# Reordering a fused gated-attention and feed-forward kernel: stages 1 and 2 software-pipelined, feed-forward tile laid out anew

## The diff under test

Stage 1: TensorE transposes tile t+1 at the head of tile t, and makes its W_qk product after the second of tile t's eight W_h chunks. The W_qk product and the small lin_k transpose move from PSUM tensor E0 to E1, so that the transposes have their banks alone. The normalized tile has three buffers, and the statistics run eight tiles ahead where they ran four ahead. Stage 2: the attention of tile tau stands ahead of the gate transposes and the W_o product of tile tau-1, and the transpose of the normalized result is that of tile tau-2; the similarities of the next group are formed one tile early. Stage 3: the xfm tile is stored by feature chunk, so that a matmul reads 512 elements in one run, and a load writes runs of 128 elements; the four loads of W2 are issued one after the other's end, and TensorE waits for each where it first needs it.

```diff
-    L = 4
+    L = 8
...
 # sync engine, stage 3
                 D["xfm"].issue(
                     sync,
-                    T["xfm3"][:, (Ti % 2) * 4 * DM + tt * DM:(Ti % 2) * 4 * DM + (tt + 1) * DM],
+                    bass.AP(T["xfm3"][:].tensor, (Ti % 2) * 4 * DM + tt * 128,
+                            [[2 * 4 * DM, 128], [512, DC], [1, 128]]),
                     xfm_sp[t, :, :])
...
 # gpsimd
         for g in range(4):
+            if g >= 1:
+                gp.wait_ge(S["sW2"], 16 * g)
             gp.dma_start(
...
 # TensorE, stage 1
+        p1_T(0)
+        p1_qk(0)
+        for t in range(NT):
+            p1_T(t + 1)
+            p1_hv(t, 0)
+            p1_hv(t, 1)
+            p1_qk(t + 1)
+            p1_hv(t, 2)
+            p1_hv(t, 3)
+            p1_linkT(t)
+            p1_hv(t, 4)
+            p1_hv(t, 5)
+            p1_linkv(t)
+            p1_hv(t, 6)
+            p1_hv(t, 7)
...
 # TensorE, stage 2
+        p2_sim(0, -1)
+        for tau in range(NT):
+            p2_quad(tau)
+            if tau % 2 == 0:
+                p2_sim(tau // 2 + 1, tau)
+            _emit_x2T(tn, tau - 2)
+            p2_gatedT(tau - 1) if tau >= 1 else None
+            if tau >= 1:
+                p2_Wo(tau - 1, tau)
...
 # TensorE, stage 3
-                              bass.AP(T["xfm3"][:].tensor,
-                                      (Ti % 2) * 4 * DM + dc * 128,
-                                      [[2 * 4 * DM, 128], [DM, 4], [1, 128]]),
+                              T["xfm3"][:, (Ti % 2) * 4 * DM + dc * 512:(Ti % 2) * 4 * DM + (dc + 1) * 512],
...
-            if Ti == 0:
-                tn.wait_ge(S["sW2"], 64)
...
+                        if Ti == 0 and tt == 0 and h == 0 and ci % 8 == 0:
+                            tn.wait_ge(S["sW2"], 16 * (ci // 8 + 1))
...
 # ScalarE, stage 1
+        p1_n0(0)
+        p1_n0(1)
+        p1_ev(0)
+        p1_qkev(0)
         for t in range(NT):
+            p1_hvev(t, 0)
+            p1_hvev(t, 1)
+            p1_ev(t + 1)
+            p1_n0(t + 2)
             u = t + L
             if u < NT:
                 stats_sq(u)
                 if u % 4 == 3:
                     sqrt_batch(u // 4)
...
+            p1_hvev(t, 2)
+            p1_hvev(t, 3)
+            p1_qkev(t + 1)
+            p1_hvev(t, 4)
+            p1_hvev(t, 5)
+            p1_hvev(t, 6)
+            p1_hvev(t, 7)
...
 # ScalarE, stage 2
+        p2_relu(0)
         for tau in range(NT):
             g = tau // 2
+            _emit_xfmev(sc, tau - 2)
             if tau % 2 == 0:
+                p2_relu(g + 1)
+            p2_gfmev(tau - 1)
             for k in (2 * tau + 3, 2 * tau + 4):
                 if k < 2 * NT:
                     load_gate_half(k)
+            p2_ln2(tau - 1)
...
 # VectorE, stage 2
+        p2_simb(0)
+        p2_attnT(0)
+        for tau in range(NT):
+            g = tau // 2
+            if tau % 2 == 0:
+                p2_gated(tau)
+                p2_simb(g + 1)
+            else:
+                p2_gated(tau)
+                p2_attnT(g + 1)
+            p2_pre2ln(tau - 1)
+        p2_pre2ln(NT - 1)
```

More of the change, by code:

```diff
@@ L359, in load_grp @@
         def load_grp(g):
-            D["qq2"].issue(sync, T["qq2"][:, (g % 2) * 256:(g % 2 + 1) * 256],
+            D["qq2"].issue(sync, T["qq2"][:, (g % 3) * 256:(g % 3 + 1) * 256],
                            ap2(qq_sp, 2 * g * 128 * 128, [[128, 128], [128 * 128, 2], [1, 128]]))
-            D["qk2"].issue(sync, T["qkk2"][:, (g % 2) * 256:(g % 2 + 1) * 256],
+            D["qk2"].issue(sync, T["qkk2"][:, (g % 3) * 256:(g % 3 + 1) * 256],
                            ap2(qkk_sp, 2 * g * 128 * 128, [[128, 128], [128 * 128, 2], [1, 128]]))
         def load_lq(u):
-            D["lq2"].issue(sync, T["lq2"][:, (u % 2) * 128:(u % 2 + 1) * 128],
+            D["lq2"].issue(sync, T["lq2"][:, (u % 3) * 128:(u % 3 + 1) * 128],
                            lq_sp[u, :, :])
-        for g in range(min(2, NG)):
+        for g in range(min(3, NG)):
             load_grp(g)
-        for u in range(min(2, NT)):
+        for u in range(min(3, NT)):
             load_lq(u)
@@ L380, in emit_sync @@
             g = tau // 2
-            if tau % 2 == 0 and g + 2 < NG:
+            if tau % 2 == 0 and g + 3 < NG:
                 wge(sync, "c_sim", g + 1)
-                load_grp(g + 2)
-            if tau + 2 < NT:
+                load_grp(g + 3)
+            if tau + 3 < NT:
                 wge(sync, "c_qlin", 4 * tau + 4)
-                load_lq(tau + 2)
+                load_lq(tau + 3)
             u = tau + 3
@@ L552, in emit_tensor, with p1_T @@
         wge(tn, "c0v", CV_FOLDS_DONE[0])
[L553 to L556, removed]
+        def p1_T(u):
+            if not (0 <= u < NT):
+                return
+            sl3 = (u % 3) * DM
+            wge(tn, "c_n0", u + 1)
+            wge(tn, "c_Tev", 2 * u - 1)
             for c in range(4):
                 mm = tn.matmul(E0[:, 1024 + c * 128:1024 + (c + 1) * 128],
-                          T["n0"][:, sl2 * DM + c * 128:sl2 * DM + (c + 1) * 128],
-                          ID, start=(c == 0), stop=(c == 3), skip_group_check=True)
+                               T["n0"][:, sl3 + c * 128:sl3 + (c + 1) * 128],
+                               ID, start=(c == 0), stop=(c == 3), skip_group_check=True)
@@ L561, in emit_tensor @@
             mm.then_inc(S["c_T"], 1)
-            wge(tn, "c_lktm", t)
+            wge(tn, "c_Tev", 2 * u)
             for c in range(4):
                 mm = tn.matmul(E0[:, 1536 + c * 128:1536 + (c + 1) * 128],
-                          T["n0"][:, sl2 * DM + (4 + c) * 128:sl2 * DM + (5 + c) * 128],
-                          ID, start=(c == 0), stop=(c == 3), skip_group_check=True)
+                               T["n0"][:, sl3 + (4 + c) * 128:sl3 + (5 + c) * 128],
+                               ID, start=(c == 0), stop=(c == 3), skip_group_check=True)
@@ L567, in emit_tensor, with p1_qk @@
             mm.then_inc(S["c_T"], 1)
-            wge(tn, "c_Tev", 2 * t + 2)
+        def p1_qk(u):
+            if not (0 <= u < NT):
+                return
+            sl2 = (u % 2) * DM
+            wge(tn, "c_Tev", 2 * u + 2)
+            wge(tn, "c_lkvadd", u - 1)
             for c in range(DC):
[L570 to L573, removed]
+                mm = tn.matmul(E1[:, 0:QKD],
+                               T["wqk"][:, c * QKD:(c + 1) * QKD],
+                               T["nfm"][:, sl2 + c * 128:sl2 + (c + 1) * 128],
+                               start=(c == 0), stop=(c == DC - 1))
@@ L574, in emit_tensor @@
             mm.then_inc(S["c_qk"], 1)
[L575 to L600, removed]
@@ new lines, in p1_hv @@
+        def p1_hv(t, s):
+            sl2 = (t % 2) * DM
+            wge(tn, "c_hvev", 8 * t + s - 1)
+            if t == 0 and s == 0:
+                wge(tn, "c_Tev", 2)
+            pslc = E0[:, (s % 2) * 512:(s % 2) * 512 + 512]
+            tn.matmul(pslc, T["ones1"][:], T["bh_eff_bf"][0:1, s * 512:(s + 1) * 512],
+                      start=True, stop=False)
+            for c in range(DC):
+                mm = tn.matmul(pslc,
+                               T["nfm"][:, sl2 + c * 128:sl2 + (c + 1) * 128],
+                               T["wh"][:, c * 2 * HID + s * 512:c * 2 * HID + (s + 1) * 512],
+                               start=False, stop=(c == DC - 1))
+            mm.then_inc(S["c_hvmm"], 1)
@@ new lines, in p1_linkT, with p1_linkv @@
+        def p1_linkT(t):
+            wge(tn, "c_heads", t + 1)
+            wge(tn, "c_lkvadd", t)
+            tn.matmul(E1[:, 512:512 + QKD],
+                      T["lkfm"][:, (t % 2) * 128:(t % 2 + 1) * 128], ID,
+                      start=True, stop=True).then_inc(S["c_lkT"], 1)
+        def p1_linkv(t):
+            wge(tn, "c_lktm", t + 1)
+            wge(tn, "c_hvev", 8 * t + 4)
+            wge(tn, "c_lkvadd", t)
+            wge(tn, "c_qkev", min(t + 2, NT))
+            for b in range(4):
+                mm = tn.matmul(E1[:, b * 512:(b + 1) * 512],
+                               T["lktm"][:, (t % 2) * 128:(t % 2 + 1) * 128],
+                               T["vt"][:, (t % 2) * HID + b * 512:(t % 2) * HID + (b + 1) * 512],
+                               start=True, stop=True)
+            mm.then_inc(S["c_lkvmm"], 1)
@@ L607, in emit_tensor, with p2_sim, p2_quad @@
         wge(tn, "c_lkvbf", 1)
-        for tau in range(NT):
-            g = tau // 2
[L610 to L622, removed]
+        def p2_sim(gg, tau):
+            if not (0 <= gg < NG):
+                return
+            D["qq2"].wait(tn, gg)
+            D["qk2"].wait(tn, gg)
+            wge(tn, "c_pre2", tau - 1)
+            wge(tn, "c_attnT", gg - 1)
+            for j in range(2):
+                mm = tn.matmul(E0[:, j * 256:(j + 1) * 256],
+                          T["qkk2"][:, (gg % 3) * 256 + j * 128:(gg % 3) * 256 + (j + 1) * 128],
```

(157 more changed lines are left out.)

109 lines of the change are left out of this document (26 added, 83 removed).

## The computation

```python
def attn(x):                                     # x: (8, 4096, 1024) f32
    normed = (x - mu) * rsqrt(var + 1e-5) * norm_g + norm_b
    hv = silu(normed @ W_h + b_h)                # 1024 -> 4096
    v, gate = hv[..., :2048], hv[..., 2048:]
    qk = silu(normed @ W_qk + b_qk)              # 1024 -> 128
    quad_q, lin_q, quad_k, lin_k = four affine copies of qk
    # tokens in groups of 256
    sim = quad_q @ quad_k.T / 256 + rel_pos_bias
    quad_out = square(relu(sim)) @ v             # inside a group
    lin_out = lin_q @ (lin_k.T @ v over the whole sequence / 4096)
    return (gate * (quad_out + lin_out)) @ W_o + b_o + x
x = layernorm(x + attn(x))
x = layernorm(x + relu(x @ W1 + b1) @ W2 + b2)   # 1024 -> 4096 -> 1024
```

## The kernel as it stood

| | |
|---|---|
| time, median of 3 | 2957.0 us |
| profiled execution | 2948.88 us |
| its span, slowest core | 2947.3 us |
| TensorE busy | 2165.7 us (73%) |
| ScalarE busy | 751.0 us (25%) |
| VectorE busy | 555.8 us (19%) |
| granted TensorE clock, mean, of all cores | 0.865 to 0.868 of full speed |
| in 700 to 1000 us (stage 1): TensorE busy, clock | 241.97 of 300 us, 0.87 |
| in 1300 to 1500 us (stage 2): TensorE busy, clock | 125.49 of 200 us, 0.78 |
| in 2200 to 2500 us (stage 3): TensorE busy, clock | 265.47 of 300 us, 0.94 |
| load of a 256 KB tile of xfm in stage 3, issue to landing | 3.6 us (median of 32) |

### Profiler output for the unedited kernel

How to read it: one execution, slowest core, us unless ns; L and a number is a source line. 1 busy time by engine, 2 the same in 40 slices (tenths; PEclk the granted TensorE clock), 3 DMA queues, 4 the chain that set the end, 5 groups by cost and what they waited for, 6 DMA issues and landing times.

```text
span 2947.3 us, 27931 instructions; the slowest of 8 cores (2929.0 to 2947.3 us)
## 1 busy us (share of the span) xinstructions
PE 2165.7 (73%) x9498; PEld 905.6 (31%) x9498; DVE 555.8 (19%) x1127; ACT 751.0 (25%) x1194; POOL 70.5 (2%) x125
## 2 busy tenths in 40 slices
PE   0387787877877825666666666597978879798988
PEld 0132232332333312222222222243433334343433
DVE  0321112111111113333333233100101010100101
ACT  0133323333333212222222222222221213222231
POOL 1000000000000000000000000000000000000000
PEclk9788888888889868877878777798989989898999
DMA  9412222122121194343434343631111020101011
GB/s 143 87 76 76 82 76 82 76 76 88 69 76 67 62 194 141 111 135 93 138 105 135 109 128 105 124 77 43 36 36 43 29 71 8 65 22 50 32 41 43
DMA packets 94451, 239.48 MB, mean 81 GB/s; under 512 B 23822, under 2 KB 32327, under 8 KB 93289
## 3 DMA queue, kind: packets, MB, share of 16 engines
q1 hardware_dynamic: 51418, 129.42, 13.3%
q10 hardware_dynamic: 23040, 75.51, 8.2%
q0 software_dynamic: 19856, 32.78, 7.0%
HBM read 171.86 MB, written 95.42 MB: 91 GB/s over the span
## 4 chain that ended last, share of the span: by engine, by line
PE 71%; ACT 8%; DVE 6%; DMA 5%; issue 5%; another core or an unknown queue 3%; ACTq 1%; SPq 1%; DVEq 0%
PE E L581 18%; PE E L678 16%; PE E L697 15%; PE E L661 8%; PE E L578 3%; PE E L632 3%; DMA xfm<-xfm_sp 2%; ACT gfm L812 2%; ACT x2bf L821 1%; DVE sums L1042 1%; ACT n L748 1%; PE E L636 1%; PE E L570 1%; PE E L596 1%
## 5 line engine op out<-in xcount | busy, mean ns | idle before, releaser
L678 PE MATMUL E<-xfm,w 128*128 128x512 bf16 x2048 | 461.0, 389 | 125.4 <-DMA xfm<-xfm_sp 125.4
L581 PE MATMUL E<-wh,nfm 128*128 128x512 bf16 x2048 | 551.9, 418 | 0.0
L697 PE MATMUL E<-w,h 128*128 128x512 bf16 x2048 | 453.2, 379 | 0.0
L678 PEld LDWEIGHTS E<-xfm,w 128*128 128x128 bf16 x2048 | 204.0, 100 | 382.2 <-issue 152.7
L581 PEld LDWEIGHTS E<-wh,nfm 128*128 128x128 bf16 x2048 | 192.8, 104 | 291.4 <-issue 139.4
L837 ACT ACTIVATE h<-E,b_fm 128x512 bf16<-128x512 f32 x256 | 175.9, 687 | 370.8 <-PE E L678 370.8
L697 PEld LDWEIGHTS E<-w,h 128*128 128x128 bf16 x2048 | 195.2, 98 | 241.2 <-issue 14.6
L661 PE MATMUL E<-wo,gfm 128*128 128x512 bf16 x1024 | 254.0, 405 | 0.0
L1063 DVE TENSOR_TENSOR pre<-E,x2r 128x1024 f32<-128x1024 f32 x32 | 39.2, 1225 | 916.7 <-PE E L697 916.7
L632 PE MATMUL E<-v,attnT 128*128 128x512 bf16 x256 | 125.0, 588 | 54.6 <-DVE attnT L1017 50.1
L710 PE MATMUL E<-ident,x2bf 128*128 128x128 bf16 x256 | 32.4, 306 | 177.2 <-ACT x2bf L821 177.2
(11 more groups left out here) (109 smaller groups left out, 1213.1 us busy)
## 6 DMA issues: line engine op xcount, KB each, us to landing
g_sp<-gt ACTq DMA_DIRECT2D x64, 512.0 KB, 2.6
g<-g_sp ACTq DMA_DIRECT2D x64, 512.0 KB, 6.5
xt<-x SPq DMA_DIRECT2D x32, 512.0 KB, 3.3
v_sp<-vt SPq DMA_DIRECT2D x32, 512.0 KB, 2.6
v<-v_sp SPq DMA_DIRECT2D x32, 512.0 KB, 7.0
x2t<-x SPq DMA_DIRECT2D x32, 512.0 KB, 5.7
x_sp<-x2f SPq DMA_DIRECT2D x32, 512.0 KB, 7.9
x2r<-x_sp SPq DMA_DIRECT2D x32, 512.0 KB, 4.6
```

What stands on the lines that cost most here:

```text
L581: mm = tn.matmul(pslc, T["nfm"][:, sl2 * DM + c * 128:sl2 * DM + (c + 1) * 128], T["wh"][:, c * 2 * HID + s * 512:c * 2 * HID + (s + 1) * ...
L678: mm = tn.matmul(ps, T["w1"][:, dc * 4096 + ci * 128:dc * 4096 + (ci + 1) * 128], bass.AP(T["xfm3"][:].tensor, (Ti % 2) * 4 * DM + dc * 12 ...
L697: mm = tn.matmul(ps, T["h1"][:, ci * 512 + tt * 128:ci * 512 + (tt + 1) * 128], T["w2"][:, ci * DM + h * 512:ci * DM + (h + 1) * 512], sta ...
```

## A guess before measuring

TensorE was taken to bound stages 1 and 2, idle once a tile and then slow. 2957 - 140 (stage 1) - 165 (stage 2) + 8 (start) + 56 (stage 3) = 2716 us, range 2635 to 2805.

## Measured

Faster: a run takes 7.9% less time than it did.

The changed kernel takes 2721.67 us (median of 8 runs) against 2955.65 us (median of 10): a ratio of 0.9213, 95% interval 0.9196 to 0.9231. A few executions were slower, with some cores at a lower granted clock; the medians include them, the ratio does not. The profiled execution's span fell from 2947.3 to 2719.9 us, 227.4 us less.

What follows compares the result with a forecast made beforehand.

Steps and rivals of the forecast that it cites:

- its two main terms: Stage 1 saves 140 us on wait and clock; stage 2 saves about 165 us.
- a net of 132 us: Stage 1: 140 us saved, against some 8 us lost at the start.
- 2.5 us a tile saved: Stage 1: the 4.5 us wait for the normalized tile goes, a W_qk wait of about 2 us comes; times 31.
- 2 us a tile for matmuls that run slowly after the wait: Stage 1: eight W_h matmuls take 3.52 us after the gap, 1.83 later; 2 us saved on the clock, times 31.
- the step that failed: Stage 2: attention (125.0 + 71.4 us) and squared similarities (50.1 us) leave the W_o-to-W_o chain; about 165 us saved.
- 40 us for relu: Stage 2: on every second tile ScalarE's relu holds up the gate copies, some 2.5 us, 40 in all.
- 40 for the rest: Stage 2: the rest of the chain between W_o products keeps 40 us of the gain.
- 56 us, 7 a round: Stage 3: eight times as many, shorter runs lengthen the loads by perhaps 7 us in each of 8 rounds.
- what the prediction feared most: Stage 3: a load's 3.6 us grows to 29, costing 400 us, about 3060 us total; chance of slower 0.03.
- The straight read: Stage 3: matmuls reading 512 elements in one run save nothing visible.
- priced at 8 us: Ahead of stage 1: statistics eight tiles ahead cost some 8 us at the start.

## Looking back

### Why the prediction was right, and where its terms were wrong

**The main cause: stage 1.** The change makes the kernel faster because TensorE no longer waits once a tile for the normalized tile in stage 1. With the new stage 1 alone the kernel before took 0.9432 of its time, 168 us of the 233 that the whole change brings; the stage went from 886.7 to 707 us, for 14 us more ahead of it. The prediction gave stage 1 a net of 132 us and stage 2 165, so it had the direction and the total (2716 us foretold, 2721.67 measured) but the wrong order of its two main terms.

**Stage 1, the waits.** The prediction counted 2.5 us a tile saved: 4.5 us of the old wait less about 2 us of a new one. The new one is 1.9 us a tile (60.5 us in 32 waits), as foretold. What it left out is that the W_qk product had waited 1.1 us a tile for its copies already (35.1 us in 32 waits), and that this wait is not added to but replaced. Idle time fell by 102.7 us, 3.3 us a tile.

**Stage 1, the clock.** The prediction counted 2 us a tile for matmuls that run slowly after the wait; busy time fell by 78.8 us, 2.5 us a tile, and the granted clock rose from 0.87 to 0.97. That this is the clock, and that idle time ahead is its cause, was shown on the kernel before: with 14 useless matmuls put into each of the waits of stage 1 it got 69 us faster, and its W_h product needed 505.0 us of TensorE for the same 2048 matmuls, not 551.9. The two levels, 1.2 and 2.4 GHz, can be read off the chain of the kernel before (start us, us, what):

```profile
1526.65 0.85 PE E L632 x2
1899.87 49.44 PE E L678 x229
```

Its attention shows two matmuls of 512 columns in 0.85 us, 0.425 us each, its W1 product 229 in 49.44 us, 0.216 us each. The Trainium skill, page "TensorE: Matmul & The Clock Gate", section "Wait — 56ns, not 53.3ns?", gives 426.7 ns at 1.2 GHz and 215.7 ns at 2.4 GHz from the start of one such matmul to the next; the traces agree. The Trainium skill, page "TensorE: Matmul & The Clock Gate", section "What's actually happening", says that the throttled state is the default and activity releases it; the runs with fillers agree.

**Stage 2, the step that failed.** The prediction took the busy time of the attention (196.4 us) and the wait for the squared similarities (50.1 us), 246.5 us together, out of the chain between one W_o product and the next, and gave back 40 us for relu and 40 for the rest: 165 us saved. Measured were 82. The attention did leave the chain, but the sizes were wrong in three places (means of TensorE's timelines, times 31 tiles):

- What left the chain was 180 us and not 246.5. From the transposes of the normalized result to the gate transposes a tile takes 1.29 us where it took 7.10. The busy times of matmuls that overlap add up to more than they take: the two groups of the attention have means of 588 and 558 ns a matmul, where the chain shows two matmuls in 0.85 us, and from the first matmul of the attention to the gate transposes a tile took 4.6 us, 147 us in 32 tiles.
- What was given back was 72 us, near the 80 foretold, but mostly for another reason. The relu does hold up the gate copies on every second tile, by 0.6 us, some 9 us in all and not 40. But the attention had also kept TensorE busy right ahead of the gate transposes and the W_o product, and behind the wait for the normalization both run slower: the W_o product takes 9.96 us a tile where it took 8.50, 45 us in all, and the stretch from the gate transposes to it 4.00 us where it took 3.12, 27 us with the relu. The attention itself got faster (196.4 to 126.6 us busy), but it lies in a wait now, where this is worth nothing. With useless matmuls in these waits the changed kernel got 79 us faster, the clock of the stage rose from 0.79 to 0.98, and the W_o product took 7.81 us a tile.
- Stage 2 begins 27 us later, which the prediction put at nothing. The change also brings third buffers for the similarity operands and lin_q, and with them third loads at the head of the sync engine's queue; by the program the third load of a kind waits until the first has landed, 27 us in the chain for the similarity operands, with the first values behind it. With the third loads placed behind the values the first wait for values fell from 33.2 to 4.5 us, but a second one of 19.2 us came up, and only about 9 us were won, within the measurement's uncertainty.

So 31 tiles took 109 us less (180 less 72, within 1 us), and the late start took back 27 of them.

**Stage 3.** The prediction kept the wait for the loads, which still follow the stores, and added 56 us, 7 a round, for eight times as many, shorter runs. The mechanism held as far as the waits show it, and the size was too large; no run changes the layout alone. In three kernels with the old layout (before, before with the new stage 1 alone, before with useless matmuls in stage 1) TensorE waited 120.6 to 134.1 us for these loads, in three with the new one 144.2 to 146.6, a mean of 19 us more, or 2.4 a round. The median load took 3.4 to 3.7 us with the old layout and 4.2 to 4.8 us with the new one. So what the prediction feared most, a load whose time grows with its number of runs, was far from what happened: most of these 3.6 us do not depend on the runs. The Trainium skill, page "DMA: Bandwidth & Descriptors", section "Specifications", asks for transfers of 512 bytes or more for the full rate; the runs are 256 bytes now (packets under 512 bytes went from 23822 to 56590), and the loss goes the way it says, but is small here. The straight read gave nothing, as foretold: the W1 product takes 461.8 us where it took 461.0.

**The start.** Statistics eight tiles ahead were priced at 8 us and cost 14.2: four more loads of 512 KB land, 4.5 to 5.4 us apart where the chain shows it, ahead of the first normalized tile. No run separates this price: the new order asks for the statistics of a group of four earlier than four tiles ahead would have them.

So the total came out within 6 us of the forecast, and the span within 14, because the shortfall in stage 2 (83 us) was nearly made up by more in stage 1 (42 us) and less lost in stage 3 (34 us). That these misses nearly cancelled was luck, and the range held for a partly wrong reason.

### What to carry to other kernels

A wait of TensorE costs more than its length where its granted clock falls in it; price both parts, idle and slow matmuls, from the rows. When work is moved out of a dependent chain, look at what it stood ahead of: here the attention had kept TensorE's clock up for the W_o product, and moving it cost that product 45 us. Price what is moved by its time in the chain and not by busy time: the attention's 196.4 us busy were 147 us. And a third buffer is not free at the head of a stage: its load stands in the same queue ahead of the one that is needed first.

### What was not expected of the hardware

Matmuls that compute nothing made both kernels faster: 434 of them took 69 us off the kernel before, 660 took 79 us off the changed one. In stage 2 of the changed kernel TensorE's waits behind the first values were of 6.1 us at most, and the mean granted clock of 689 us was 0.79; with the waits filled it was 0.98.

In the changed kernel with the third loads of stage 2 placed behind the first values, the issue of a load of 64 KB in the sync engine's queue took 19.23 us, and of one of 32 KB 9.91 us, where most loads around them were issued in 0.3 to 1 us. It is not new there: in the kernel before the issue of a load of 32 KB took 10.42 us at the same place. No semaphore is named for it in the traces. In these stretches the queue that loads W1 had 66.7% (912 to 944 us) and 75.0% (1043 to 1055 us in the kernel before) of the transfer engines' time; that this held the issues is not shown.
